# Key reads of the first row split between two queues, row scaling moved in a decoder's router

**Profile.** How to read it: one execution, slowest core, us unless ns; L and a number is a source line. 1 busy time by engine, 2 the same in 40 slices (tenths; PEclk the granted TensorE clock), 3 DMA queues, 4 the chain that set the end, 5 groups by cost and what they waited for, 6 DMA issues and landing times.

```text
span 792.6 us, 14874 instructions
## 1 busy us (share of the span) xinstructions
PE 757.4 (96%) x4436; PEld 623.4 (79%) x4436; DVE 538.9 (68%) x1961; ACT 440.9 (56%) x1481; POOL 386.8 (49%) x450
## 2 busy tenths in 40 slices
PE   6879999999999989999999999999999999999997
PEld 5657777877877767888888888888888888888874
DVE  5856665665576477776777777677676677677765
ACT  4668767767787844443443543544544444444556
POOL 5653544544544547545445455455455454463411
PEclk9989999999999999999999999999999999999999
DMA  8871332333332143113113013012012012100002
GB/s 305 215 215 57 120 98 92 117 104 94 117 104 81 57 130 120 37 32 94 30 38 93 28 41 94 28 41 93 27 41 91 30 41 83 38 14 2 16 1 106
DMA packets 64701, 62.73 MB, mean 79 GB/s; under 512 B 4688, under 2 KB 50912, under 8 KB 64624
## 3 DMA queue, kind: packets, MB, share of 16 engines
q1 hardware_dynamic: 63856, 59.62, 24.3%
q0 software_dynamic: 768, 2.18, 0.8%
HBM read 46.06 MB, written 15.73 MB: 78 GB/s over the span
## 4 chain that ended last, share of the span: by engine, by line
PE 81%; ACT 7%; DVE 6%; issue 3%; POOL 1%; DMA 1%; ACTq 0%; DVEq 0%; SPq 0%; POOLq 0%
PE bank L1361 11%; PE bank L1363 11%; PE bank L1362 11%; PE bank L1705 7%; PE bank L1701 7%; PE bank L1702 7%; PE bank L1639 7%; PE bank L1369 6%; ACT exps L672 4%; PE bank L1479 3%; PE bank L1349 2%; PE bank L1734 2%; PE bank L1731 2%; PE bank L1732 2%; PE bank L1470 2%
## 5 line engine op out<-in xcount | busy, mean ns | idle before, releaser
L506 POOL TENSOR_TENSOR probs<-exps,rsums 128x256 f32<-128x256 f32 x256 | 163.8, 654 | 153.1 <-DVE rsums L997 147.1
L672 ACT ACTIVATE exps<-neg_scores,neg_max 128x128 f32<-128x128 f32 x512 | 199.3, 394 | 24.2 <-DVE neg_max L989 21.8
L904 ACT CAST pT_h<-bank 128x512 fp32r<-128x512 f32 x64 | 37.4, 585 | 137.5 <-PE bank L1369 137.5
L1361 PE MATMUL bank<-xn2T_l,wq_h 128*128 128x512 f32 x256 | 106.0, 414 | 0.9 <-POOL wq_l L563 0.7
L908 ACT CAST oT_h<-bank 128x512 fp32r<-128x512 f32 x64 | 37.6, 587 | 114.0 <-PE bank L1734 114.0
L1701 PE MATMUL bank<-wo_l,oT_h 128*128 128x512 f32 x256 | 100.4, 392 | 0.0
L1363 PE MATMUL bank<-xn2T_h,wq_l 128*128 128x512 f32 x256 | 100.3, 392 | 0.0
L1362 PE MATMUL bank<-xn2T_h,wq_h 128*128 128x512 f32 x256 | 99.9, 390 | 0.0
L1702 PE MATMUL bank<-wo_h,oT_h 128*128 128x512 f32 x256 | 99.7, 389 | 0.0
L672 ACT ACTIVATION_READ_ACCUMULATOR exps<-neg_scores,neg_max 128x1 f32 x512 | 97.4, 190 | 0.0
L563 POOL TENSOR_TENSOR wq_l<-ring,wq_h 128x512 fp32r<-128x512 f32 x32 | 41.3, 1291 | 96.4 <-ACT wq_h L831 96.4
(11 more groups left out here) (180 smaller groups left out, 1667.5 us busy)
## 6 DMA issues: line engine op xcount, KB each, us to landing
ring<-in_L_xattn_Wq SPq DMA_DIRECT2D x32, 256.0 KB, 2.8
ring<-in_L_xattn_Wo SPq DMA_DIRECT2D x32, 256.0 KB, 2.6
q_stack<-q_split SPq DMA_DIRECT2D x48, 128.0 KB, 2.5
k_cross<-kxT SPq DMA_DIRECT2D x8, 512.0 KB, 3.2
v_cross<-vx SPq DMA_DIRECT2D x8, 512.0 KB, 2.9
k_g<-k_cross SPq DMA_DIRECT2D x8, 512.0 KB, 3.7
v_in<-v_cross SPq DMA_DIRECT2D x8, 512.0 KB, 5.5
X<-in_x SPq DMA_DIRECT2D x8, 256.0 KB, 7.3
```

What stands on the lines that cost most here:

```text
L506: nc.gpsimd.tensor_tensor(probs[:, i, h], exps[:, i, h], rsums[:, i, h].unsqueeze(2).to_broadcast([P, UH // 2, P]), ALU.mult)\
L672: last = nc.scalar.activation(exps[:, i, h, :], neg_scores[:, i, h, :], ACT.Exp, bias=neg_max[:, i, h:h + 1], scale=-1.0, accum_out=sums[: ...
L1361: nc.tensor.matmul(ps, a_h, b_l, start=(first and t == 0), stop=False)
```

**Old kernel.**

- median of 3 runs: 795.03 us (794.74 to 796.24)
- profiled execution: time, span: 794.92 us, 792.6 us
- TensorE busy: 757.4 us, 96%
- VectorE, ScalarE, GpSimd busy: 68%, 56%, 49%
- granted TensorE clock, mean: 0.994

**Computes.**

```python
# self-attention: 32 heads of 16, 8 key heads, rotary, causal
x = x + self_attention(layernorm(x), Wq, Wk, Wv, Wo)
# cross-attention: 32 heads of 128, 8 key heads, rotary at given positions, mask
x = x + cross_attention(layernorm(x), ctx, pos, mask, Wq, Wk, Wv, Wo)
# router over 64 experts
flat = layernorm(x).reshape(T, H)
logits = flat @ router_weight.T + router_bias
scores = softmax(logits)
topk_w, topk_idx = top_k(scores, 8)
w_dense = zeros((T, E)).at[arange(T)[:, None], topk_idx].add(topk_w)
x = x + (flat * topk_w.sum(-1, keepdims=True) + w_dense @ expert_bias)
```

**Patch.** For row 0, four of the six reads of the key stack are issued on GpSimd's queue, between the first and the other two of the weights that GpSimd splits; the other two stay with SyncE. At the start TensorE does 2 and 9 filler products instead of 7 and 10, and the first weight is cast and split in front of the turned row. At the end the turning of rows 5 and 6 and the logits of row 5 come earlier in TensorE's order; ScalarE scales rows 3 and 4 in front of the copy of the last weights instead of behind it, and each scaled row is released by itself.

```diff
@@ -202,7 +202,7 @@
         stack_zero, k_out, q_out = sem("stack_zero"), sem("k_out"), sem("q_out")
-        k_stack_in, q_stack_in = sem("k_stack_in"), [sem("q_stack_in0"), sem("q_stack_in1")]
+        k_stack0_in, k_stack_in, q_stack_in = sem("k_stack0_in"), sem("k_stack_in"), [sem("q_stack_in0"), sem("q_stack_in1")]
         kxT_ps, kxT_ready = sem("kxT_ps"), sem("kxT_ready")
@@ -252,7 +252,7 @@
         PICKED = -3.0e38
-        SUMS_TURNED = {3: (0, 1), 4: (2,), 5: (3,), 6: (4,), 7: (5,)}
+        SUMS_TURNED = {3: (0, 1), 4: (2,), 5: (3,), 6: (4,), 7: (5, 6)}
         TURNED_BANK = [4, 4, 1]
@@ -298,6 +298,13 @@
+        def read_keys(engine, r, part, e, done):
+
+            a = part * PART + e * SD
+            engine.dma_start(as_read(k_stack[a:a + SD, r % 2, :, e * P:(e + 1) * P]),
+                             k_split[K_PARTS[part]].rearrange("(c e d) t -> e d c t", e=2, d=SD)[e])\
+                .then_inc(done, 16)
+
         block = whole.enter_context(nc.Block())
@@ -341,12 +348,9 @@
                 sp.wait_ge(s_ready, ONE + max(r - 1, 0) * NU)
-                for part, of in enumerate(K_PARTS):
+                for part in range(3) if r else range(2, 3):
                     for e in range(2):
-                        a = part * PART + e * SD
-                        sp.dma_start(as_read(k_stack[a:a + SD, r % 2, :, e * P:(e + 1) * P]),
-                                     k_split[of].rearrange("(c e d) t -> e d c t", e=2, d=SD)[e])\
-                            .then_inc(k_stack_in, 16)
+                        read_keys(sp, r, part, e, k_stack_in)
@@ -394,7 +398,7 @@
-                sp.wait_ge(k_stack_in, 96 * r)
+                sp.wait_ge(k_stack_in, 96 * r - 64)
                 sp.wait_ge(q_stack_in[0], 48 * r)
@@ -543,7 +547,13 @@
             query_sum(0)
-            split_pool(POOL_W)
+            split_pool(POOL_W[0:1])
+            pool.wait_ge(stack_zero, 2)
+            pool.wait_ge(k_out, 32)
+            for part in range(2):
+                for e in range(2):
+                    read_keys(pool, 0, part, e, k_stack0_in)
+            split_pool(POOL_W[1:3])
             query_sum(1)
@@ -788,8 +798,9 @@
             spread_of(0, 1, 1)
+            split_high1(range(0, 1))
             take_xnT(0)
-            split_high1(range(0, 5))
+            split_high1(range(1, 5))
             take_v(0)
@@ -887,9 +898,8 @@
                 for b in range(*BATCHES[k]):
-                    last = nc.scalar.activation(X[:, b, :], X[:, b, :], ACT.Identity, bias=offset[:, b:b + 1],
-                                                scale=factor[:, b:b + 1])
-                last.then_inc(own_done, 1)
+                    nc.scalar.activation(X[:, b, :], X[:, b, :], ACT.Identity, bias=offset[:, b:b + 1],
+                                         scale=factor[:, b:b + 1]).then_inc(own_done, 1)
@@ -941,15 +951,14 @@
             group(NG - 1, 1, True)
-            copy_row(6)
             copy_row(7)
...
             router_exponentials(2)
+            add_own(1)
             copy_weights(2)
-            add_own(1)
             add_own(2)
@@ -1160,8 +1169,9 @@
             nc.vector.tensor_scalar(posu[:], posn[:], 0.0, float(MAXPOS - 1), ALU.max, ALU.min).then_inc(pos_ready, 1)
+            split_low1(range(0, 1))
             low_xnT(0)
-            split_low1(range(0, 3))
+            split_low1(range(1, 3))
             first_statistics(range(1, 2))
@@ -1272,8 +1282,8 @@
             def finish(k, rows):
-                dve.wait_ge(own_done, k + 1)
                 for b in rows:
+                    dve.wait_ge(own_done, b + 1)
                     dve.wait_ge(mix_ps, b + 1)
@@ -1447,7 +1457,8 @@
                     pe.wait_ge(stack_zero, 2)
-                    pe.wait_ge(k_stack_in, 96 * (r + 1))
+                    pe.wait_ge(k_stack0_in, 64)
+                    pe.wait_ge(k_stack_in, 96 * (r + 1) - 64)
                     pe.wait_ge(q_stack_in[0], 48 * (r + 1))
@@ -1543,9 +1554,9 @@
             pe.wait_ge(ident_in, 16)
-            keep_busy(7)
+            keep_busy(2)
             turn_x(0)
-            keep_busy(10)
+            keep_busy(9)
             wait_for_split(pe, 1)
@@ -1725,6 +1736,8 @@
                         make_piece(m, g + ahead, half, head, (LEAD + b) % 2, m - 1, range(0, 1))
+                    if last_group and b == 7:
+                        turn_sum(5)
                     pe.wait_ge(pT_ready, ONE + n + 1)
@@ -1748,7 +1761,7 @@
                     if last_group:
-                        for done in SUMS_TURNED.get(b, ()):
+                        for done in SUMS_TURNED.get(b, ()) if b < 7 else (6,):
                             turn_sum(done)
@@ -1761,9 +1774,9 @@
             turn_weights(0)
-            turn_sum(6)
+            logits(2, (5,))
             turn_sum(7)
-            logits(2, (5, 6, 7))
+            logits(2, (6, 7))
             turn_weights(1)
```

**Outcome.** About level: a run takes 0.23% less time than it did.

The changed kernel took 793.09 us (median of 18 runs, 791.81 to 795.13) beside 794.9 us before (18 runs, 794.02 to 797.15). The ratio is 0.9977, 95% interval 0.9969 to 0.9986: faster by about 1.8 us, with 1.1 to 2.5 us inside the interval. The time lies inside the predicted range; the gain is half of the 3.7 us that were forecast.

What follows compares the result with a forecast made beforehand. TensorE is 96% busy, but the change acts at its two ends, where it waits on others. Start 1.6, key reads 0.2 and end 1.9 sum to 3.7 us off 795.03, so 791.4 us, range 789.6 to 793.8.

Steps and rivals of the forecast that it cites:

- the start: Transpose, cast, split, first projection: the projection comes an estimated 2 us earlier, of which 1.6 us is kept.
- the key reads: Stacks: the scores' 1.15 us wait goes, but the masks still follow VectorE's weight split; 0 to 0.4 us, summed as 0.2.
- the end: ScalarE's scaling and the last three finishes: reordering and row-by-row release, with stores crowding a little, give 1.9 us.
- the order of the scaling: End: two of five scalings go into ScalarE's idle time before the last weights' copy, worth 1.4 us.
- the release row by row: End: releasing each row by itself lets finishing overlap the scaling, another 0.7 us.
- crowded stores: End: the stores then crowd a little, leaving 1.9 us of the 1.4 and 0.7 us.
- a step failed: Start: with 2 fillers instead of 7 the transpose comes about 2 us earlier, and the first projection 2 us earlier.
- the way in which the time could have ended slower: GpSimd's reads land late, its weight splits delay the first row's normalisation by 3 us or more; about 797 us, chance 0.06.

**Why the prediction held in direction and was half wrong in size.**

**Main cause.** The kernel got faster mainly because ScalarE's scaling of the finished rows at the very end no longer holds the last finishes: with only that part of the change the kernel took 792.93 us beside 794.65 us, ratio 0.9977, the same as the whole change. Before, ScalarE copied the last expert weights, then scaled five rows for 3.63 us, and VectorE began the last three finishes (2.07 us) only when all five were scaled. Now two of the five are scaled before that copy, while TensorE is still mixing, and each row is free as soon as it is scaled. The chain that ended last then runs from the copy through the last mix to a single finish of 0.75 us.

**The sum.** Forecast were 1.6 us for the start, 0.2 for the key reads and 1.9 for the end, 3.7 us together (795.03 less 3.7 is 791.3, not the stated 791.4). With the end left as before, the start and the key reads together took 793.51 us beside 794.65, 1.0 us less instead of 1.8; the scaling at the end alone gave 1.8 us, and the whole change gave 1.8. So of the missing 1.9 us some 0.8 belong to the start and the key reads and 0.1 to the end. The remaining 1.0 us is what the parts give more than the whole, and its cause stays open (see below).

**The end, forecast 1.9 us: right, 1.8 us measured.** Its two prices were 1.4 us for the order of the scaling and 0.7 for the release row by row. With the release alone the stretch from the first router logits to the last finish shrank by 1.3 us, and by 1.9 us with both, so counted this way the order adds 0.6. The order without the release was not run. An estimate from the rows of before is 1.4 us: the three finishes would start two scalings of 0.7 us sooner, and the last mix, over at 787.32 us, would not hold them. So the two overlap, and which of them is priced first decides the split. With both, the last mix is the limit, in all four traces that have both. The 0.2 us taken off for crowded stores is shown by no trace: stores land 2.1 us (median) after their issue before and after.

**The start, forecast 1.6 us: 1.0 us measured (0.2 to 1.8, key reads included), and here a step failed.** The prediction said that with 2 fillers in front instead of 7 the row is turned about 2 us earlier, and that the first projection follows 2 us earlier. The first half is right. Both are counted here from the landing of the identity, the matrix that the fillers and the turning use and that TensorE waits for at the start. From there to the turning of the row it was 3.0 us before (8.89 - 5.86) and 1.0 us after (7.72 - 6.71). The second half is wrong: the projection came after 5.56 us instead of 6.51, 1.0 us earlier. In the three other profiled executions with the old start it came after 7.05 to 7.09 us, and in the two others with the same new start after 5.52 and 5.57, so the most that the traces show is about 1.5 us. What the prediction left out are the 9 fillers behind the turned row. At 0.12 us a pass, as behind the turned row before (2.40 us for 20), their 18 passes would have been over near 10.7 us (8.57 + 18 x 0.12, an estimate). They took 0.225 us each, 4.05 us in all, and the projection began at 12.27. That they held it was measured: with 2 instead of 9 behind the turned row the projection started 2.0 us sooner. The time by itself does not refute the 1.6 us, which lies inside the interval.

The passes were slow because TensorE's granted clock had not risen yet. The list of its changes in the trace begins with a rise to 1.00, the level of 2.4 GHz, at 8.76 us before the change and at 12.64 us after it. Passes in front of the rise took 0.228 us (3.19 us for 14, before) and 0.225 us (after), passes behind it 0.12. The views of busy times by stretch do not show this. Below are the fillers of the changed kernel, those of the one before, and a stretch of the changed kernel in which TensorE has not begun; the figure after POOL's busy time is the granted clock.

```profile
8.60:12.30 3.70, 3.70 (x20) 3.70 (x19) 2.61 (x3) 2.48 (x3) 2.46 (x3) 1.00 1.06 408
```

```profile
9.30:11.70 2.40, 2.40 (x22) 2.23 (x20) 1.30 (x2) 2.17 (x3) 0.66 (x1) 1.00 1.07 408
```

```profile
5.00:6.00 1.00, 0.00 (x0) 0.00 (x0) 0.87 (x2) 0.86 (x1) 0.62 (x1) 1.00 0.96 308
```

All three print 1.00, but only the second lies behind the first entry of the list. In front of it the printed figure is not a reading, and the durations decide. In all eight profiled executions the passes get fast where that first entry stands.

The Trainium skill, page "TensorE: Matmul & The Clock Gate", section "What's actually happening", says that the array's clock is gated by how busy the engine has been recently. The trace agrees in that the rise comes only behind TensorE's first work, which began at 5.86 us before and at 6.71 us after.

When the clock rose, TensorE had done the 14 filler passes before the change; after it, 4 passes, the transposes and 18 more. Counted from TensorE's first work the rise came after 2.9, 4.0, 4.2 and 5.1 us in the four executions with the old start, and after 5.5, 5.9 and 6.1 us in the three with the new one. As it differs by 2.2 us with one and the same start, it is not shown how much of the later rise the missing fillers cause. With only 2 fillers behind the turned row the first products of the projection ran at half speed too, and the rotation behind it came 0.4 us sooner, the router's first logits 1.2 us sooner, counted from the landing.

**What the profiled pair hid.** The two profiles alone would have said that the start gave nothing (first rotation at 15.60 us and 15.62 us). The identity, 64 KB behind row 0 and half a megabyte of weights, landed between 5.46 and 6.71 us in eight profiled executions, and TensorE's first work waits for it. Counted from there the rotation comes 9.7 to 10.3 us later in the four kernels with the old start, and 8.7 to 9.0 us later in the three with the new one. The execution profiled after the change happened to have the latest landing.

**The key reads, forecast 0 to 0.4 us: nothing that the traces show, as the prediction said it could be.** The scores started 1.32 us sooner, and the masks behind them at 29.61 us instead of 29.60, as VectorE splits a weight and rotates the next row's queries in front of them. Counted from the landing the masks came 0.84 us sooner (22.90 us instead of 23.74), and the first rotation 0.83 us sooner (8.91 instead of 9.74), so the start accounts for it. No run has the key reads by themselves. GpSimd's four reads took 2.10 us to issue, and its next split started at 24.13 us in both kernels, so the way in which the time could have ended slower did not arise.

**What stays open.** The start and the scaling together, without TensorE's new order at the end, gave 2.6 us (792.2 us beside 795.06); the whole change gave 1.8. The prediction has no term for this order, and gives no reason for leaving it out. Alone it measured 0.7 us slower with an interval from 0.2 us faster to 1.7 us slower, while its trace shows the end 0.2 us shorter. The intervals overlap, so it isn't shown that this order costs anything. What is shown is that it doesn't carry the gain: it ends the last logits sooner, but the last batch's exponentials stand in ScalarE's list behind the first three scalings.

A part of the scatter goes with the granted clock. With the new order alone the four executions with a mean granted clock of 0.991 to 0.993 took 796.06 to 798.29 us, and the seven others, at 0.994 and 0.995, had a median of 794.79, beside 794.65 before. With the start alone the three executions at 0.992 took 795.32 to 795.52 us, the nine others 792.57 to 793.81. After the whole change the three of 18 at 0.992 took 794.71 to 795.13 us, where the median of all is 793.09. With fewer fillers behind the turned row the two of five at 0.992 were no longer than the rest. Of 52 executions of the kernel before that were measured beside these runs, two had 0.992. No trace of those longer executions was kept, so where their clock was lower, and whether the change brings that about, is not shown.

**What to carry to other kernels.**

Where a fast engine finishes rows that a slower list prepares, release each row by itself first: here this alone gave 1.3 of the 1.9 us by which release and order together shortened the end, and it needs no reordering. Price filler work by the speed that the engine has at that place, and remember that a filler which isn't over when its successor is ready is a delay. When two profiles are compared at the start of a kernel, count from the landing of the first load that everything waits for, since that landing differs from execution to execution by as much as the change under study.

**What the runs showed of the hardware that was not expected.**

In eight profiled executions the granted clock of TensorE rose to 1.00 between 8.76 and 12.95 us of the span. In front of that a filler pass of 128 columns took 0.225 us, behind it 0.12, and the views print 1.00 for both: at the start of a kernel a printed 1.00 does not mean full speed. And the landing of one small load (64 KB) behind larger ones took from 3.7 to 4.9 us after its issue in eight executions with the same issues in front of it.
